# One product per rope unit: swapped halves copied crosswise on ScalarE, their table product on GpSimd

## The chip, the cores and the metric

The kernel runs on the eight cores of one Trainium2 chip. Two cores share one of four batches: the first computes positions 0 to 511, the second 512 to 1023, and both run the same program. There is no traffic between cores. The time is that of the slowest core, in microseconds (us) on the device.

Engine names below: PE is TensorE, DVE VectorE, ACT ScalarE, POOL GpSimd, SP SyncE. Each has its own queue of instructions, worked off in order; semaphores tie them together.

## What is computed

Four blocks, each on the layer norm of x and added to x: an attention block, a feed-forward block with ternary weights, an RWKV block, and the same feed-forward block again. The change touches the attention block alone, and in it the rotary embedding (rope) of the queries and keys:

```python
kv_c = x @ W_kv; kv_c = kv_c * rsqrt(mean(kv_c * kv_c) + EPS) * g_kv
q_c = x @ W_q
k_content, v, q_content = heads(kv_c @ W_kdec), heads(kv_c @ W_vdec), heads(q_c @ W_qdec)   # 16 heads of 8
q_rope, k_rope = heads(q_c @ W_qrope), heads(x @ W_krope)                                   # 16 heads of 32
def _apply_rope(x, cos, sin):
    x1, x2 = x[..., :16], x[..., 16:]
    return x * cos + concatenate([-x2, x1]) * sin
q, k = concatenate([q_content, q_rope]), concatenate([k_content, k_rope])
out = softmax(causal(q @ k.T / sqrt(40))) @ v @ W_o
```

x is 4 x 1024 x 128 in fp32.

## The kernel before

**Layout.** Activations lie transposed, features on partitions and 512 positions in a row. Each core holds keys and values of 1024 positions in two halves of 512 (k = 0 and 1) and queries for its own 512. The 16 heads are four groups (g) of four.

**Rope units.** A rope unit u is one group's 4 x 32 = 128 rope rows for one half, of the queries or of the keys: 16 units (12 to 15 are the queries of half 1; 8 to 11 the keys of half 1), taken in `UNIT_ORDER` 0, 1, 2, 3, 8, 4, 5, 9, 6, 10, 7, 11, 12, 13, 14, 15. The rows stand by number inside the head, so partitions 0 to 63 hold x1 of the four heads and 64 to 127 hold x2. The work of a unit:

- `rope_rows` on PE (L591 to L600) makes two products into two PSUM banks: "raw" (the rows) and "swapped" (the rows with halves exchanged, from the same weights begun 64 columns later; the weights hold 192 columns a group for that, `RW`, L70). Each is an fp32 product of 512 columns, two entries of the trace.
- On DVE, `raw_product` (L1021) multiplies raw by cos into `low`, and `swapped_product` (L1030) swapped by the signed sin into `high`. Tiles are `rope_f` (for units 9 and 10, slots of `probs`).
- `rope_sum` on POOL (L1222) adds the two.
- `rope_high` on ACT (L855) rounds the sum to fp32r, and `rope_rest` on DVE (L1036) takes what rounding left.
- For half 0, four `restack` products on PE (L602) with a picking matrix lay high and low parts into the score operand of each head, and `stacked` copies them out, three on ACT (L860), one on DVE (L1042). For half 1, `fill` on POOL (L1228) issues DMAs that do the same; for units 12 to 15 it also moves the content rows.

**Order.** `make_order` (L138) writes one list of jobs that all engines follow. Its `tick(t)` (L171) lays the jobs of a step of the rope stage: the rows of unit t, high and low of the unit before, the products of unit t, a fill of the unit before, and the restacks of the unit two before. `half_one` puts the latent products of half 1 between ticks (`turn`, `kv`, `qT`, `kvT`, `v`), and from the fifth tick on score `piece`s for the row maxima (PE L637, DVE L1058) go in. Units 13, 14 and 15 are laid among the score steps (PE L661, ACT L880), after the `pairs` mark. On POOL a unit's `rope_sum` stands at the place of `swapped_mul`, ahead of the fill of the unit before.

**Banks.** `place` (L276) gives a PSUM bank to each product: of the open banks (seven, then five, then three) the one longest unused whose reader has been emitted; if there is none it emits the reader early. `READ_BY` (L270) names the reader.

**Maxima.** When a stage's pieces are done, `maximum` transposes the row maxima, `split` on DVE writes `m_parts` (L1082), and SP moves them by small DMAs into a row of the queries (L1337); the first score step of that stage waits for them on PE (L652).

**Loads.** ACT's queue loads the constants, `w_early` in two parts (L930, L931: the second holds the rope weights and `w_o`) and a mask. SP loads x of half 0 and the tables of half 0, waits for the second part of `w_early` (L1355), then loads x and tables of half 1. The layer norm of half 1 (`ln pro1`, L977) stands on DVE ahead of the content differences (L1018) and the rest of unit 0.

Of the kernel before, what the change touches and what calls it, by code (L numbers as in the profile page):

```python
# [69 lines left out]
RW = P + P // 2  # L70
EARLY = dict(w_kv=KVR, w_q=QR, w_dec=P, w_vdec=P, w_qrope=G * RW, w_krope=G * RW, w_o=C)
# [58 lines left out]
def rows(u):  # L130
    return [("raw", u), ("swapped", u)]


def products(u):
    return [("raw_mul", u), ("swapped_mul", u)]


def make_order():  # L138
# [32 lines left out]
    def tick(t, *early):  # L171
# [19 lines left out]
        *rows(0), ("raw_mul", 0), ("kv_scale", 0), ("kvT", 0), ("swapped_mul", 0), ("kvT_copy", 0), *rows(1), ("ln", "pro1"),  # L191
# [79 lines left out]
    raw="raw_mul", swapped="swapped_mul", restack="stacked", turn="turned", qT="qT_copy", kv="kv_mean", kvT="kvT_copy", content="content_low",  # L271
    v="v_copy", maximum="split", out="normalise", heads="heads_copy", project="project_add", abs_sum="scales", hidden="gelu",
    ffn_out="ffn_add", rk="clamp", rv="kv_mul", rr="tanh", rwkv_out="rwkv_add")


def place(jobs):  # L276

    where, had, before = {}, [0] * NSHARED, None
    holds, open_ = [None] * NSHARED, range(NSHARED)
    last_use = [-1] * NSHARED
    order, emitted = [], set()

    def emit(job):
        nonlocal open_, before
        if job in emitted:
            return
        if job[0] in READ_BY:  # L290
            def is_free(b):
                return holds[b] is None or (READ_BY[holds[b][0]], *holds[b][1:]) in emitted
            oldest = sorted(open_, key=lambda b: last_use[b])
            bank = next((b for b in oldest if is_free(b)), oldest[0])
            if not is_free(bank):
                kind, *at = holds[bank]
                reader = (READ_BY[kind], *at)
                if kind == "content":
                    emit(("content_high", *at))
# [12 lines left out]

    for job in jobs:
        emit(job)
    return order, where, before
# [18 lines left out]
def build_program(nc, x, rope_table, k_rows, q_row, const, future, head_picks, early, late, w12, out):  # L334
    with ExitStack() as ctx:  # L335
# [116 lines left out]
        rope_low = sem("rope_low")  # L452
        a_full, max_done, max_joined, max_rounded = sem("a_full"), sem("max_done"), sem("max_joined"), sem("max_rounded")
# [79 lines left out]
        def _(pe):  # L533
# [57 lines left out]
            def rope_rows(kind, u):  # L591
# [3 lines left out]
                if u == 0 and kind == "raw":  # L595
                    pe.wait_ge(early_rope_in, 16)
                w, src = (w_qrope, qkvT[k][Q0:P, :]) if x_ == 0 else (w_krope, xT[k])
                ps = take(kind, u)
                start = g * RW + (P // 2 if kind == "swapped" else 0)
                give(nc.tensor.matmul(ps[:, :], w[:, start:start + P], src, start=True, stop=True), kind, u)  # L600
# [158 lines left out]
            for kind, *at in ORDER:  # L759
# [14 lines left out]
                elif kind in ("raw", "swapped"):  # L774
                    rope_rows(kind, *at)
# [30 lines left out]
        def _(act):  # L806
# [38 lines left out]
            def set_v(k):  # L845
# [7 lines left out]
                freed(ins, "v", k)  # L853

# [81 lines left out]
            for kind, *at in ORDER:  # L936
# [8 lines left out]
                elif kind == "v_copy":  # L945
                    set_v(*at)
                elif kind == "high":
# [22 lines left out]
        def _(dve):  # L970
# [50 lines left out]
            def raw_product(u):  # L1021
                cols = slice(u // MOVED * H, (u // MOVED + 1) * H)
                if u % MOVED == 0:
                    dve.wait_ge(table_in[u // MOVED], 16)
                ps = full(dve, "raw", u)
                slot_free(dve, u)
                high, low = rope_plain(u)
                freed(nc.vector.tensor_tensor(low, ps[:, :], table[:, 0, cols], ALU.mult), "raw", u)  # L1028

            def swapped_product(u):  # L1030
                cols = slice(u // MOVED * H, (u // MOVED + 1) * H)
                ps = full(dve, "swapped", u)
                high, low = rope_plain(u)
                freed(nc.vector.tensor_tensor(high, ps[:, :], table[:, 1, cols], ALU.mult), "swapped", u)  # L1034
# [125 lines left out]
            for kind, *at in ORDER:  # L1160
# [10 lines left out]
                elif kind == "raw_mul":  # L1171
                    raw_product(*at)
                elif kind == "swapped_mul":
                    swapped_product(*at)
# [36 lines left out]
        def _(pool):  # L1211
# [10 lines left out]
            def rope_sum(u):  # L1222
                high, low = rope_plain(u)
                read(pool, "raw", u)
                read(pool, "swapped", u)
# [73 lines left out]
            for kind, *at in ORDER:  # L1299
# [6 lines left out]
                elif kind == "swapped_mul":  # L1306
# [114 lines left out]
def rope_weights(w):  # L1421

    w = by_number(w, ROPE, HG).reshape(w.shape[0], G, P)
    return np.concatenate([w, w[:, :, 0:P // 2]], 2).reshape(w.shape[0], G * RW)
# [47 lines left out]
```

## Time and profile before

| | us |
|---|---|
| median of the runs shown (2 runs) | 351.51 |
| the profiled execution, its own time | 351.29 |
| its span on the slowest core (core 5) | 349.3 |
| spans of the eight cores | 340.4 to 349.3 |
| PE, DVE, ACT, POOL busy (core 5) | 294.4, 201.4, 148.8, 82.9 |

The profiled execution's time is its span and 2.0 us around it. In the rows, a line of the timeline begins with the start and the busy time in us, and ends with the idle time ahead of it and what ended that; a line of groups ends with busy us and mean ns. "Clock" is the granted TensorE clock as a share of 2.4 GHz: 1.00 is that, 0.50 is 1.2 GHz.

### The profile page before, as it was taken

To read this page: it belongs to the slowest core of one execution; us is meant where nothing else is said; L and a number is where in the kernel's file an instruction comes from. 1 tells how busy PE (TensorE), PEld (TensorE's weight loads), DVE (VectorE), ACT (ScalarE), POOL (GpSimd) and SP (SyncE) were. 2 spreads that over 40 slices of the span, in tenths; PEclk is the share of its full clock that TensorE was granted. 3 is DMA by queue.
4 is the path that set the end of the run, shared out by engine and by line. 5 is a ranking of instruction groups with operands and counts; after the bars stand their busy time and mean duration, and the time that the engine had idled before them with its cause. 6 is when DMAs were issued, how large, how long until landed. Compare 5 with 4: busy or idle time off the path is not lost. (4 is left out here: it accounts for less than half of the span.)

```text
span 349.3 us, 4960 instructions; the slowest of 8 cores (340.4 to 349.3 us)
## 1 busy us (share of the span) xinstructions
PE 294.4 (84%) x1684; PEld 177.0 (51%) x1684; DVE 201.4 (58%) x605; ACT 148.8 (43%) x291; POOL 82.9 (24%) x108
## 2 busy tenths in 40 slices
PE   0869997978994969998899999889799989958746
PEld 0425453534363435665565556555566555536535
DVE  3227466676364574676788792786783856121540
ACT  2123353333232023564465456344357556752611
POOL 4222162443070421550206910100000002000210
PEclk9995799897576595899999999999899999987976
DMA  6933544465273280995100000000000000000000
GB/s 148 198 39 67 75 77 55 66 97 84 28 106 33 44 94 1 120 128 67 59 6 0 4 0 2 0 1 2 1 4 0 3 0 3 2 1 0 0 18 15
DMA packets 6633, 14.37 MB, mean 41 GB/s; under 512 B 1706, under 2 KB 2602, under 8 KB 6602
## 3 DMA queue, kind: packets, MB, share of 16 engines
q0 software_dynamic: 3344, 8.43, 17.9%
q1 hardware_dynamic: 2688, 4.40, 7.3%
q10 hardware_dynamic: 576, 1.23, 1.2%
q8 instruction: 14, 0.23, 0.3%
q14 instruction: 11, 0.09, 0.1%
HBM read 4.22 MB, written 0.26 MB: 13 GB/s over the span
## 5 line engine op out<-in xcount | busy, mean ns | idle before, releaser
L880 ACT ACTIVATE probs<-b_ps 128x512 f32<-128x512 f32 (+1 forms) x160 | 86.4, 555 | 119.5 <-PE b_ps L666 65.3
L637 PE MATMUL a_ps<-k,q 121*128 121x512 f32 (+2 forms) x192 | 79.3, 444 | 11.0 <-DVE mx L1061 8.1
L1058 DVE CUSTOM_DVE_ANT_0 a_ps<-a_ps,future_strip 128x128 f32<-128x128 f32 (+3 forms) x128 | 62.2, 499 | 38.9 <-PE a_ps L637 38.0
L661 PE MATMUL b_ps<-q,k 123*128 123x256 f32 x320 | 74.1, 320 | 8.7 <-DMA q<-m_parts 8.2
L661 PEld LDWEIGHTS b_ps<-q,k 123*128 123x128 f32 x320 | 57.1, 204 | 24.8 <-DMA q<-m_parts 9.2
L637 PEld LDWEIGHTS a_ps<-k,q 121*128 121x128 f32 x192 | 37.2, 205 | 47.7 <-DVE mx L1061 19.9
L1061 DVE TENSOR_REDUCE mx<-a_ps 128x1 f32<-128x512 f32 x64 | 44.0, 687 | 23.6 <-PE a_ps L637 22.6
L685 PE MATMUL acc<-probs,v_all 128*32 128x256 f32 (+1 forms) x640 | 49.8, 385 | 0.0
L1216 POOL TENSOR_TENSOR rstd<-var_eps,half_neg 128x2 f32<-128x2 f32 (+1 forms) x10 | 8.3, 830 | 116.4 <-DVE var_eps L984 116.4
L1226 POOL TENSOR_TENSOR rope_f<-rope_f 128x512 f32<-128x512 f32 x14 | 17.8, 1271 | 73.9 <-DVE rope_f L1034 73.9
L666 PE MATMUL b_ps<-future_rows,ident_b 128*128 128x256 bf16 x64 | 19.5, 305 | 0.0
L685 PEld LDWEIGHTS acc<-probs,v_all 128*32 128x32 f32 x640 | 12.9, 110 | 11.2 <-issue 0.9
L1058 DVE DVE_READ_ACCUMULATOR2_ANT mx<- 128x1 f32 x128 | 18.0, 140 | 0.0
L552 PE MATMUL shared<-consts,xn 128*128 128x128 f32 x26 | 5.2, 313 | 12.6 <-DVE xn L994 12.6
L858 ACT ACTIVATE rope<-rope_f 128x512 fp32r<-128x512 f32 x14 | 8.8, 629 | 15.8 <-POOL rope_f L1226 15.6
L600 PE MATMUL shared<-qkvT,w_early 64*128 64x512 f32 x20 | 15.4, 899 | 0.0
L613 PE MATMUL shared<-rope,pick 128*96 128x512 f32 x38 | 13.6, 473 | 1.1 <-DVE probs L1028 1.1
L1040 DVE TENSOR_TENSOR rope<-rope_f,rope 128x512 fp32r<-128x512 f32 x14 | 9.6, 687 | 7.6 <-ACT rope L858 7.6
L613 PE MATMUL b_ps<-rope,pick 128*96 128x512 f32 x26 | 10.3, 510 | 4.2 <-issue 3.6
L977 DVE BATCH_NORM_STATS2 stats<-xs 128x6 f32<-128x128 f32 x28 | 6.4, 281 | 9.6 <-DMA xs<-x 9.5
L994 DVE TENSOR_SCALAR xn<-xs,mv,rstd 128x128 f32<-128x128 f32 x28 | 8.7, 363 | 4.5 <-POOL rstd L1216 4.5
L552 PEld LDWEIGHTS shared<-consts,xn 128*128 128x128 f32 x26 | 3.5, 158 | 13.9 <-issue 8.8
(202 smaller groups left out, 383.5 us busy)
## 6 DMA issues: line engine op xcount, KB each, us to landing
q<-rope POOLq DMA_DIRECT2D x12, 256.0 KB, 6.0
k<-rope POOLq DMA_DIRECT2D x6, 256.0 KB, 6.2
k<-probs POOLq DMA_DIRECT2D x6, 256.0 KB, 5.7
table<-rope_table SPq DMA_DIRECT2D x2, 512.0 KB, 11.5
w_early<-early ACTq DMA_DIRECT2D x1, 832.0 KB, 10.8
q<-cont SPq DMA_DIRECT2D x12, 64.0 KB
k<-cont SPq DMA_DIRECT2D x12, 64.0 KB
q<-cont POOLq DMA_DIRECT2D x12, 64.0 KB, 7.7
```

What stands on the lines that cost most here:

```text
L600: give(nc.tensor.matmul(ps[:, :], w[:, start:start + P], src, start=True, stop=True), kind, u)
L613: ins = nc.tensor.matmul(ps[0:3 * ROPE, :], pick[:, start:start + 3 * ROPE], part, start=n == 0, stop=n == 1)
L637: nc.tensor.matmul(a_ps[n % A_RING][:, 0:wide], q_stack[i // HB][0:FLAG_ROW + 1, HG * g + h, i % HB * P:(i % HB + 1) * P], k_stack[kh][0:F ...
L661: ins = nc.tensor.matmul(ps[:, hh * Q:(hh + 1) * Q], k_stack[j // HB][0:NROW, h, j % HB * P:(j % HB + 1) * P], q_stack[c * Q // H][0:NROW, ...
L666: ins = nc.tensor.matmul(blocks, ident_b[:], future_rows[:].unsqueeze(1).broadcast_to([P, 2, P]), start=False, stop=True)
L685: ins = nc.tensor.matmul(acc[32 * h:32 * h + VW, lo:Q], v_all[:, j, a:a + VW], row[:, h % 2 * Q + lo:(h % 2 + 1) * Q], start=(j == 0), sto ...
L858: nc.scalar.activation(high, low, ACT.Copy).then_inc(rope_rounded, 1)
L880: nc.scalar.activation(dst, src, ACT.Exp, scale=SCALE).then_inc(probs_ready, 1)
L1040: nc.vector.tensor_tensor(low, rope_plain(u)[1], high.bitcast(F32), ALU.subtract).then_inc(rope_low, 1)
L1058: ins = nc.vector.tensor_tensor_reduce(ps, ps, future_strip[:, H - width:H], 1.0, NEVER, ALU.add, ALU.max, accum_out=dst)
L1061: ins = nc.vector.tensor_reduce(dst, ps, AX.X, ALU.max)
L1226: nc.gpsimd.tensor_tensor(low, low, high, ALU.add).then_inc(rope_added, 1)
```

## The change

Only the raw rows are multiplied out on PE. ACT copies the two halves of the PSUM rows crosswise into `high` (two instructions over 64 partitions each). DVE multiplies the PSUM rows by cos as before, now after ACT's copies, since the bank has one releasing reader. POOL multiplies `high` by the signed sin in place, waits for that, and adds. The weights shrink from 192 to 128 columns a group, for queries and keys. The order and the banks come from the same rules, with one PSUM row set a unit. In the diff, `swap` is ACT's, `rotate` DVE's and `rope_sum` POOL's; the last now stands at the place of `rotate` in the order.

```diff
-RW = P + P // 2
-EARLY = dict(w_kv=KVR, w_q=QR, w_dec=P, w_vdec=P, w_qrope=G * RW, w_krope=G * RW, w_o=C)
+HALF = P // 2
+EARLY = dict(w_kv=KVR, w_q=QR, w_dec=P, w_vdec=P, w_qrope=G * P, w_krope=G * P, w_o=C)
 def rows(u):
-    return [("raw", u), ("swapped", u)]
+    return [("raw", u)]
 def products(u):
-    return [("raw_mul", u), ("swapped_mul", u)]
+    return [("swap", u), ("rotate", u)]
...
-        *rows(0), ("raw_mul", 0), ("kv_scale", 0), ("kvT", 0), ("swapped_mul", 0), ("kvT_copy", 0), *rows(1), ("ln", "pro1"),
+        *rows(0), ("swap", 0), ("rotate", 0), ("kv_scale", 0), ("kvT", 0), ("kvT_copy", 0), *rows(1), ("ln", "pro1"),
...
-    raw="raw_mul", swapped="swapped_mul", restack="stacked", turn="turned", qT="qT_copy", kv="kv_mean", kvT="kvT_copy", content="content_low",
+    raw="rotate", restack="stacked", turn="turned", qT="qT_copy", kv="kv_mean", kvT="kvT_copy", content="content_low",
+FIRST_READER = dict(content="content_high", raw="swap")
...
+            def swap(u):
+                ps = full(act, "raw", u)
+                slot_free(act, u)
+                high, low = rope_plain(u)
+                nc.scalar.activation(high[0:HALF, :], ps[HALF:P, :], ACT.Copy)
+                nc.scalar.activation(high[HALF:P, :], ps[0:HALF, :], ACT.Copy).then_inc(half_turned, 1)
...
-            def raw_product(u):
+            def rotate(u):
                 ps = full(dve, "raw", u)
                 slot_free(dve, u)
                 high, low = rope_plain(u)
+                dve.wait_ge(half_turned, TURN_OF[u] + 1)
                 freed(nc.vector.tensor_tensor(low, ps[:, :], table[:, 0, cols], ALU.mult), "raw", u)
-            def swapped_product(u):
-                ps = full(dve, "swapped", u)
-                freed(nc.vector.tensor_tensor(high, ps[:, :], table[:, 1, cols], ALU.mult), "swapped", u)
...
             def rope_sum(u):
+                if u % MOVED == 0:
+                    pool.wait_ge(table_in[u // MOVED], 16)
+                pool.wait_ge(half_turned, TURN_OF[u] + 1)
+                nc.gpsimd.tensor_tensor(high, high, table[:, 1, cols], ALU.mult).then_inc(rope_turned, 1)
+                pool.wait_ge(rope_turned, TURN_OF[u] + 1)
                 read(pool, "raw", u)
-                read(pool, "swapped", u)
                 nc.gpsimd.tensor_tensor(low, low, high, ALU.add).then_inc(rope_added, 1)
```

## Rows read from the trace of the kernel before

**Rows 1.** The page: busy time and instructions of each engine; granted clock in forty slices.

```profile
PE 294.4 (84%) x1684; PEld 177.0 (51%) x1684; DVE 201.4 (58%) x605; ACT 148.8 (43%) x291; POOL 82.9 (24%) x108
...
PEclk9995799897576595899999999999899999987976
```

**Rows 2.** The cores: span and mean granted clock of the slowest and the fastest.

```profile
core 5: 349.3 us, clock 0.888
core 6: 340.4 us, clock 0.915
```

**Rows 3.** Stretches of core 5: length, busy time by engine, clock, DMA share, GB/s.

```profile
26.00:39.00 13.00, 12.03 (x27) 6.75 (x28) 8.11 (x15) 4.63 (x11) 3.97 (x4) 0.50 0.41 69
...
59.50:62.50 3.00, 3.00 (x8) 1.44 (x6) 1.29 (x2) 1.20 (x2) 0.00 (x0) 0.52 0.00 0
...
84.00:100.00 16.00, 15.63 (x43) 7.68 (x42) 7.60 (x29) 3.46 (x7) 4.29 (x8) 0.50 0.45 71
...
108.00:120.00 12.00, 10.60 (x33) 6.05 (x33) 6.26 (x18) 2.48 (x5) 1.94 (x3) 0.50 0.01 1
```

**Rows 4.** Timeline of core 5: one tick of the rope stage, sum to sum.

```profile
53.72 1.27 POOL L1226 TENSOR_TENSOR rope_f<-rope_f 128x512 f32<-128x512 f32 x1 [2.16 <-DVE rope_f L1034]
...
55.02 0.63 ACT L858 ACTIVATE rope<-rope_f 128x512 fp32r<-128x512 f32 x1 [3.38 <-POOL rope_f L1226]
...
55.69 0.69 DVE L1040 TENSOR_TENSOR rope<-rope_f,rope 128x512 fp32r<-128x512 f32 x1 [1.48 <-ACT rope L858]
...
56.30 0.68 DVE L1028 TENSOR_TENSOR probs<-shared,table 128x512 f32<-128x512 f32 x1
56.90 0.68 DVE L1034 TENSOR_TENSOR probs<-b_ps,table 128x512 f32<-128x512 f32 x1
...
57.73 1.26 POOL L1226 TENSOR_TENSOR probs<-probs 128x512 f32<-128x512 f32 x1 [2.73 <-DVE probs L1034]
```

**Rows 5.** Timeline of core 5: first and last of the twelve sums of the stage counted.

```profile
28.21 1.27 POOL L1226 TENSOR_TENSOR rope_f<-rope_f 128x512 f32<-128x512 f32 x1 [2.04 <-DVE rope_f L1034]
...
81.68 1.26 POOL L1226 TENSOR_TENSOR rope_f<-rope_f 128x512 f32<-128x512 f32 x1 [2.73 <-DVE rope_f L1034]
```

**Rows 6.** Groups by form on ACT and POOL, and three copies in a row.

```profile
L832 ACT ACTIVATE qkvT<-b_ps 64x512 f32<-64x512 f32 x1 | 0.6, 593 | 1.0 <-PE b_ps L558 1.0
...
L836 ACT ACTIVATE qkvT<-b_ps,consts 32x512 f32<-32x512 f32 x2 | 1.4, 678 | 5.4 <-PE b_ps L573 5.4
...
L1226 POOL TENSOR_TENSOR rope_f<-rope_f 128x512 f32<-128x512 f32 x14 | 17.8, 1271 | 73.9 <-DVE rope_f L1034 73.9
...
L1285 POOL TENSOR_TENSOR table<-table,er 128x256 f32<-128x256 f32 x2 | 1.5, 726 | 0.2
...
79.63 1.64 ACT L864 ACTIVATE q<-shared 96x512 fp32r<-96x512 f32 x3
```

**Rows 7.** Timeline of core 5: unit 13 among the score steps.

```profile
91.60 3.78 PE L600 MATMUL shared<-qkvT,w_early 64*128 64x512 f32 x4
...
97.47 1.66 POOL L1236 DMA_DIRECT2D q<-rope  x3
...
109.40 0.80 PE L661 MATMUL b_ps<-q,k 123*128 123x256 f32 x2 [4.52 <-DMA q<-m_parts]
```

**Rows 8.** The loads: DVE's wait, the second weight load, and traffic from 7.5 to 12.5.

```profile
23.58 0.87 DVE L977 BATCH_NORM_STATS2 stats<-xs 128x6 f32<-128x128 f32 x4 [6.23 <-DMA xs<-x]
...
w_early<-early ACTq DMA_DIRECT2D x1, 832.0 KB, 10.8
...
DMA packets 647, 1.43 MB, mean 286 GB/s; under 512 B 139, under 2 KB 267, under 8 KB 646
```

**Rows 9.** Timeline of core 5: the same POOL power twice, and DVE beside the second.

```profile
13.47 1.04 POOL L1220 TENSOR_TENSOR kv_rms<-kv_mean,half_neg 128x4 f32<-128x4 f32 x1 [3.44 <-DVE kv_mean L1008]
...
46.56 0.69 DVE L1040 TENSOR_TENSOR rope<-rope_f,rope 128x512 fp32r<-128x512 f32 x1
...
46.70 1.43 POOL L1220 TENSOR_TENSOR kv_rms<-kv_mean,half_neg 128x4 f32<-128x4 f32 x1 [1.75 <-DVE kv_mean L1008]
```

More of the change, by code:

```diff
@@ L297, in emit @@
                 reader = (READ_BY[kind], *at)
-                if kind == "content":
-                    emit(("content_high", *at))
+                if kind in FIRST_READER:
+                    emit((FIRST_READER[kind], *at))
                 emit(reader)
@@ L452, in build_program @@
         rope_low = sem("rope_low")
+        half_turned, rope_turned = sem("half_turned"), sem("rope_turned")
         a_full, max_done, max_joined, max_rounded = sem("a_full"), sem("max_done"), sem("max_joined"), sem("max_rounded")
@@ L589, in values_of, with rope_rows @@
                 give(ins, "v", k)
-            def rope_rows(kind, u):
+            def rope_rows(u):
                 k, g, x_ = rope_unit(u)
                 read(pe, "qT" if x_ == 0 else "turn", k if x_ == 0 else f"pro{k}")
-                if u == 0 and kind == "raw":
+                if u == 0:
                     pe.wait_ge(early_rope_in, 16)
                 w, src = (w_qrope, qkvT[k][Q0:P, :]) if x_ == 0 else (w_krope, xT[k])
-                ps = take(kind, u)
-                start = g * RW + (P // 2 if kind == "swapped" else 0)
-                give(nc.tensor.matmul(ps[:, :], w[:, start:start + P], src, start=True, stop=True), kind, u)
+                ps = take("raw", u)
+                give(nc.tensor.matmul(ps[:, :], w[:, g * P:(g + 1) * P], src, start=True, stop=True), "raw", u)
             def restack(u, h):
@@ L773, in _ @@
                     values_of(*at)
-                elif kind in ("raw", "swapped"):
-                    rope_rows(kind, *at)
+                elif kind == "raw":
+                    rope_rows(*at)
                 elif kind == "restack":
@@ L946, in _ @@
                     set_v(*at)
+                elif kind == "swap":
+                    swap(*at)
                 elif kind == "high":
@@ L1170, in _ @@
                     content_low(*at)
[L1171 to L1174, printed above, removed]
+                elif kind == "rotate":
+                    rotate(*at)
                 elif kind == "low":
@@ L1305, in _ @@
                     kv_root(*at)
-                elif kind == "swapped_mul":
+                elif kind == "rotate":
                     rope_sum(*at)
@@ L1421, in rope_weights @@
 def rope_weights(w):
-    w = by_number(w, ROPE, HG).reshape(w.shape[0], G, P)
-    return np.concatenate([w, w[:, :, 0:P // 2]], 2).reshape(w.shape[0], G * RW)
+    return by_number(w, ROPE, HG)
 def kernel(L0_attn_a_x, L0_attn_a_W_kv, L0_attn_a_g_kv, L0_attn_a_W_kdec, L0_attn_a_W_vdec, L0_attn_a_W_q, L0_attn_a_W_qdec,
```

3 lines of the change are left out of this document (1 added, 2 removed).

## The prediction

> **What bounds the kernel now.** I read the page first. PE is busy 84% of the span, no other engine over 58%, and the granted clock falls in several slices [rows 1]. The view of the cores shows what that clock is worth: the slowest core ran at 0.888 and the fastest at 0.915, 8.9 us apart on the same program [rows 2]. The chain that ended last covers only the final 25 us, so it says nothing about the rope stage. I therefore cut core 5 into stretches. The clock is at its lower level, 1.2 GHz, around 26 to 39, 59.5 to 62.5, 84 to 100 and 108 to 120, and PE is busy in 88% or more of each: where the clock is low, PE is what is late [rows 3]. Ahead of each fall PE had stood wholly or partly.
>
> In the rope stage at full clock something else is late. The timeline of one tick shows a closed chain: the sum on POOL, rounding on ACT (+1.30), subtraction on DVE, two products on DVE, and the next sum 4.01 us after the first, with no engine waiting for PE [rows 4]. The twelve sums from unit 1 to unit 12 start between 28.21 and 81.68, so eleven ticks take 53.47 us, 4.86 on average [rows 5]. Four of them lie at that floor (3.98 to 4.01); the other seven (4.39 to 6.42) are held by PE, or by ACT's and DVE's queues where the latent products of half 1 stand between.
>
> **What the change costs and saves, part by part.**
>
> *The new chain.* After POOL's sum come ACT's rounding, then in ACT's queue the two crosswise copies of the next unit, then POOL's product and POOL's sum. No row shows a copy between partition halves. The nearest is a copy of 64 partitions, 0.593; the dearest small copy is 0.678; of three copies in a row each takes 0.55 [rows 6]. I take 1.1 for the two (bounds 1.1 and 1.36). POOL's sum takes 1.271, and its product has the same shape, so I take the same; its wait for its own result costs 0.1 (0.2 over two such pairs) [rows 6]. With 0.03 from POOL to ACT and 0.15 from DVE to POOL, taken for ACT to POOL too [rows 4], the floor becomes 0.03 + 0.63 + 1.1 + 0.15 + 1.27 + 0.1 + 1.27 = 4.55, against 4.01. DVE's subtraction and its one product lie beside this. DVE waits for the copies at `rotate`; behind it in its queue stand a piece, one stacked copy and a piece (some 1.7 us), and they fit beside POOL's 2.64. Behind ACT's copies stand three stacked copies, 1.64 [rows 6], which fit there too. A fill on POOL (1.66 [rows 7]) fits beside rounding and copies (1.9), but with 0.2 to spare.
>
> *PE.* A product less saves 1.0 us at full clock, 1.89 at half (half of the 3.78 in [rows 7]). It counts only where PE is late.
>
> *The stage.* I laid the eleven ticks with these durations (units 2, 3, 8, 4, 5, 9, 6, 10, 7, 11, 12; before to after): 4.0 to 4.5, 5.0 to 5.1, 6.4 to 6.5, 4.9 to 4.5, 5.1 to 4.5, 4.0 to 4.5, 6.4 to 5.9, 4.4 to 4.5, 4.0 to 4.9, 5.2 to 5.6, 4.0 to 4.6. Ticks at the floor lose half a microsecond. Those of 4, 5 and 6, in which PE's second product was late, gain. Those of 3 and 8 stay, since ACT's queue, with the values of half 0 or the turned rows ahead of `high`, holds them. The tick of 7 loses because ACT's copies of the values of half 1 stand ahead of rounding 10 and the longer chain follows. That of 11 loses because its rows, by the bank rules, still take the bank that the first `split` releases. Sum 55.2: **+1.7**. Bounds: all eleven at the new floor, 50.1, is -3.4; all eleven longer by 0.55 is +6.1.
>
> *The start.* DVE stands 6.23 us for x of half 1, and unit 0's rest and unit 1 wait behind that [rows 8]. In the wait ACT's copies of unit 0 and 1 cost nothing; only one product, not two, then follows on DVE. Unit 1's sum waits for POOL's power of half 1, its own product (1.27) and this: 27.6 instead of 28.21, **-0.6**. The load of x is issued when the second weight load has landed, and that shrinks by 256 KB of 832. At the traffic then, 286 GB/s [rows 8], that is 0.9 us: **-0.9**. If x came in no earlier it is 0; by the load's own 10.8 us for 832 KB [rows 8] it is -3.3. With the wait gone, the layer norm is late next, unchanged. If that cover went altogether, the copies of units 0 and 1 would cost 2.2.
>
> *The late units.* Unit 13 lies among score steps at half clock. From its rows' start to the fill behind it: 5.87 us [rows 7]. After: 1.89 on PE, 0.1, 1.1 on ACT, 0.15, 2.64 on POOL, again 5.88. The score step that waited for the maxima's DMA starts 11.9 us after the fill begins [rows 7], behind the fill's traffic. So the fill comes no earlier, the step neither, and PE's 1.89 turns into a longer wait. Unit 14 repeats the pattern with the same 5.87 and 11.9. Behind unit 15's fill no wait of this kind follows at once, only a shorter one later, behind the last fill: I take two thirds of 1.89, **-1.3**. Bounds for the three: -5.7 (all of PE's time counts) and +1.8 (each swap is held 0.6 by an exponential ahead of it on ACT).
>
> Nothing later changes. **Sum**: +1.7 - 0.6 - 0.9 - 1.3 = -1.1. From the profiled execution's own 351.29 (span 349.3 and 2.0 around it) that is 350.2; the median shown lies 0.2 above it, so I say **350.4**.
>
> **A page against it.** Rows first: POOL's small power took 1.04 us alone and 1.43 where DVE's subtraction of two SBUF tiles lay beside its start [rows 9]. The Trainium skill, "SBUF — State Buffer", section "Who interferes with whom", says that DVE and GpSimd share a pair of ports, held exclusively, and that a DVE instruction with two SBUF inputs contends with a GpSimd instruction that reads SBUF. This trace agrees, with that 0.39.
>
> **Rivals.**
>
> 1. *The port is paid for each tick.* The subtraction of a tick comes to lie beside POOL's product, and POOL takes 0.39 more [rows 9]. The floor is then 4.94; five ticks at 4.5 lengthen by 0.4 each and those at 4.6 and 4.9 another 0.4 together: +2.4, so 352.8. For it: POOL works twice as long in a tick. Against: by my layout the subtraction is over half a microsecond before POOL starts. That is the page's rule carried out as a mechanism here.
>
> 2. *The clock falls longer in the middle* (the slower side). Between the last restack of unit 4 and the turned kv of half 1, PE would stand some 4.5 us, as DVE's queue is no earlier and PE has less to do; before it stood two short times and had 3 us of low clock [rows 3]. Before the low stretch from 108 PE had stood 4.52 us [rows 7], and it covers the 12 us shown; the one from 84 covers 16 [rows 3]. A tick at half clock needs 1.89 for the rows, 3.8 for four restacks and 1.1 for two pieces, 6.8 instead of 4.55, so two more such ticks cost +4.5: 354.9. It decides where the low stretch outlasts the unit after the turned kv. Against: PE at half clock still hides under 6-us ticks.
>
> 3. *PE's time counts everywhere.* The slowest core is the one whose low stretches fall worst, and there a product less is worth 1.89. Ticks at the new floor -3.4, start -1.5, late units -5.7: -10.6, 340.9. Against: the fill's traffic in [rows 7].
>
> 4. *The change moves only a load that is hidden.* Without the 0.9: 351.3.
>
> **How the numbers follow.** Forecast 0.46; the hidden load 0.14; the port 0.12; the clock 0.15; PE everywhere 0.13. About 2% (7 us) is what a measurement of this kernel can tell from no change. Below 344.5 lies most of the third rival and little else: 0.12. Above 358.5 only the first two rivals together with a bad fall of the clock: 0.08. Within: 0.80. The range reaches up through rival 2 with rival 1's half on top, 356.5, and down to 344.0, a third of the way from rival 3 to the forecast, as which core is slowest hangs on where its low stretches fall.
>
> **What would show it.** Right: PE's rope products 32 instead of 64 entries; 32 copies of 0.55 to 0.6 on ACT; POOL's product 1.27, so floor ticks of 4.5 to 4.6; 5.9 from the late units' rows to the fill and 11.9 from there to the step, with a longer wait for the maxima's DMA; DVE's layer norm of half 1 near 22.7. Wrong: copies well above 0.68, POOL above 1.4 beside DVE, ticks below 4.5, a low stretch over 10 us from 57, or a step nearer than 11 us to its fill.

## The result, and the profile after

The kernel after takes 359.79 us (median of 11 runs, 358.27 to 362.53) against 351.47 for the kernel before (10 runs): a ratio of 1.0275, 95% interval 1.0229 to 1.0320. Timed once more, in another set of runs, it was 1.022 (1.0173 to 1.0268). The forecast of 350.4 and its range up to 356.5 missed it.

The page of the profile after, its slowest core: busy time by engine, granted clock in forty slices, and the first of the queues that load instructions.

```profile
PE 289.2 (81%) x1652; PEld 174.9 (49%) x1652; DVE 195.2 (55%) x589; ACT 167.2 (47%) x323; POOL 103.1 (29%) x124
...
PEclk9999899855557596998799989999999999985987
...
q8 instruction: 13, 0.21, 0.3%
```

The view of the cores: the slowest and the fastest.

```profile
core 2: 355.9 us, clock 0.871
...
core 6: 351.0 us, clock 0.883
```

PE lost 5 us of work [rows 1], ACT and POOL gained 18 and 20, and the clock fell on every core: the fastest core now is slower than the slowest was [rows 2]. Core 5 again, in the order of the prediction. First its stage, the first and last of the twelve sums, in the timeline:

```profile
29.50 1.28 POOL L1238 TENSOR_TENSOR rope_f<-rope_f 128x512 f32<-128x512 f32 x1
...
84.82 1.26 POOL L1238 TENSOR_TENSOR rope_f<-rope_f 128x512 f32<-128x512 f32 x1
```

The eleven ticks take 55.32, where they took 53.47 [rows 5]: +1.85. One tick at the floor, in the timeline of the same core, sum to sum:

```profile
52.47 1.29 POOL L1238 TENSOR_TENSOR rope_f<-rope_f 128x512 f32<-128x512 f32 x1
...
53.80 0.63 ACT L869 ACTIVATE rope<-rope_f 128x512 fp32r<-128x512 f32 x1 [2.76 <-POOL rope_f L1238]
54.45 0.59 ACT L863 ACTIVATE probs<-shared 64x512 f32<-64x512 f32 x1
...
55.05 0.59 ACT L864 ACTIVATE probs<-shared 64x512 f32<-64x512 f32 x1
...
55.72 1.26 POOL L1235 TENSOR_TENSOR probs<-probs,table 128x512 f32<-128x512 f32 x1 [1.96 <-ACT probs L864]
...
57.06 1.29 POOL L1238 TENSOR_TENSOR probs<-probs 128x512 f32<-128x512 f32 x1
```

It is the chain that was laid out: rounding, two copies, product, sum, 4.59 against 4.01 [rows 4]. So far the prediction holds. The fences that follow show what it didn't see, or had only as a rival. The start, core 5:

```profile
15.85 0.59 ACT L863 ACTIVATE rope_f<-a_ps 64x512 f32<-64x512 f32 x1 [1.41 <-PE a_ps L603]
16.46 0.59 ACT L864 ACTIVATE rope_f<-a_ps 64x512 f32<-64x512 f32 x1
17.18 0.69 DVE L1043 TENSOR_TENSOR rope_f<-a_ps,table 128x512 f32<-128x512 f32 x1 [4.09 <-ACT rope_f L864]
17.19 1.26 POOL L1235 TENSOR_TENSOR rope_f<-rope_f,table 128x512 f32<-128x512 f32 x1 [2.97 <-ACT rope_f L864]
17.79 0.81 DVE L1025 TENSOR_TENSOR kvn<-kvn,kv_rms 128x128 f32<-128x128 f32 x1
18.52 0.86 DVE L990 BATCH_NORM_STATS2 stats<-xs 128x6 f32<-128x128 f32 x4
...
18.66 1.04 PE L577 MATMUL a_ps<-consts,kvn 128*32 128x128 f32 x4 [2.84 <-DVE kvn L1025]
...
21.62 2.07 PE L585 MATMUL b_ps<-qkvT,w_early 32*128 32x512 f32 x2
...
23.62 2.07 PE L585 MATMUL shared<-qkvT,w_early 64*128 64x512 f32 x2
...
24.36 0.69 DVE L1031 TENSOR_TENSOR cont<-b_ps,cont 128x512 fp32r<-128x512 f32 x1 [4.36 <-ACT cont L846]
...
28.14 1.28 POOL L1235 TENSOR_TENSOR rope_f<-rope_f,table 128x512 f32<-128x512 f32 x1 [7.05 <-ACT rope_f L864]
```

`rotate(0)` waits for ACT's copies, and `kv_scale` (L1025), which feeds PE, stands behind it in DVE's queue. PE therefore stands 2.84 us, and the content products that follow (L585) take 2.07 for two entries, as long as two entries of 512 columns take where the clock reads 0.50 (L603 on core 0 at 95.17, shown further below). x of half 1, on which DVE stood 6.23 us before [rows 8], is there at 18.52 without a wait, where the prediction looked for the layer norm near 22.7; DVE now stands 4.36 for the content instead. Then, how x of half 0 lands (DVE's first layer norm), on core 1 and on core 0:

```profile
7.11 0.87 DVE L990 BATCH_NORM_STATS2 stats<-xs 128x6 f32<-128x128 f32 x4 [5.85 <-DMA xs<-x]
...
4.17 0.87 DVE L990 BATCH_NORM_STATS2 stats<-xs 128x6 f32<-128x128 f32 x4 [2.92 <-DMA xs<-x]
```

On cores 1, 2, 4 and 7, one of each pair, that load lands some 3 us later than on the others; in the profile before it begins at 4.30 to 4.79 on all eight. All of such a core's work starts 3 us late: unit 1's sum begins at 32.5 in the mean on these four and at 29.5 on the others, against 27.7 before.

In the stage PE stands once more, for the scaled kv of half 1 (L1025, L1012 before). Core 5 before, and after:

```profile
59.19 0.66 PE L573 MATMUL b_ps<-consts,kvn 128*32 128x128 f32 x4 [1.33 <-DVE kvn L1012]
```

```profile
58.55 1.04 PE L577 MATMUL shared<-consts,kvn 128*32 128x128 f32 x4 [4.89 <-DVE kvn L1025]
```

The wait is 1.32 to 1.34 on the eight cores before and 4.86 to 4.90 after. Within it the granted clock falls, and it then reads 0.50 for 3 to 7 us. The tick of 6, which lies there, takes 6.9 on all eight cores, against 6.1 in the mean before.

The table below cuts each profiled execution in three, by the starts of POOL's sums: to unit 1's sum, the eleven ticks, and the rest to the end; each number is the mean over the eight cores.

| | first sum | eleven ticks | rest | mean span | slowest | ratio (interval) |
|---|---|---|---|---|---|---|
| before | 27.7 | 51.2 | 266.3 | 345.2 | 349.3 | 1 |
| after | 31.0 | 55.7 | 267.1 | 353.8 | 355.9 | 1.0275 (1.0229 to 1.0320) |
| start alone | 29.3 | 48.5 | 266.2 | 344.0 | 345.6 | 0.991 (0.987 to 0.9951) |
| stage alone | 28.8 | 56.1 | 267.0 | 352.0 | 356.0 | 1.0124 (1.007 to 1.0178) |
| late units alone | 27.9 | 51.3 | 266.5 | 345.7 | 350.6 | 0.9981 (0.9936 to 1.0026) |

The stage costs 4.5 in the mean, not 1.85, because core 5 was not like the others: before, the eleven ticks took 53.6 and 53.5 on cores 0 and 5, 52.7 on core 1, but 49.0 to 51.1 on the other five. After, they take 55.3 to 56.2 on all. Tick by tick, in the mean over the cores: those of 2, 9, 7 and 12, at the floor before, lose 0.6 each, and those of 3 and 10 lose 0.3 and 0.2, in all 2.9; those of 6 and 11 lose 0.8 and 1.4; those of 8, 4 and 5 together gain 0.6.

### The profile page after: what moved, and what is told of

The parts are those of the page before. It is cut to its first block and busy times, and to the rows that moved or that the text cites. A ratio compares the mean times of both kernels' runs of the same rounds, so it can differ in the third digit from the quotient of the medians.

```text
span 355.9 us, 4928 instructions; the slowest of 8 cores (351.0 to 355.9 us)
## 1 busy us (share of the span) xinstructions
PE 289.2 (81%) x1652; PEld 174.9 (49%) x1652; DVE 195.2 (55%) x589; ACT 167.2 (47%) x323; POOL 103.1 (29%) x124
## 5 line engine op out<-in xcount | busy, mean ns | idle before, releaser
L640 PE MATMUL a_ps<-k,q 121*128 121x512 f32 (+2 forms) x192 | 81.6, 458 | 10.5 <-DVE mx L1070 7.5
L664 PE MATMUL b_ps<-q,k 123*128 123x256 f32 x320 | 74.6, 322 | 10.7 <-DMA q<-m_parts 10.2
L640 PEld LDWEIGHTS a_ps<-k,q 121*128 121x128 f32 x192 | 38.7, 214 | 48.7 <-DVE mx L1070 18.3
L1235 POOL TENSOR_TENSOR rope_f<-rope_f,table 128x512 f32<-128x512 f32 x14 | 17.8, 1270 | 62.7 <-ACT rope_f L864 62.6
L1043 DVE TENSOR_TENSOR rope_f<-shared,table 128x512 f32<-128x512 f32 x8 | 5.5, 692 | 10.6 <-ACT rope_f L864 10.6
L616 PEld LDWEIGHTS shared<-rope,pick 128*96 128x96 f32 x34 | 6.1, 196 | 8.9 <-issue 6.6
```

The source lines that it names most:

```text
L616: ins = nc.tensor.matmul(ps[0:3 * ROPE, :], pick[:, start:start + 3 * ROPE], part, start=n == 0, stop=n == 1)
L640: nc.tensor.matmul(a_ps[n % A_RING][:, 0:wide], q_stack[i // HB][0:FLAG_ROW + 1, HG * g + h, i % HB * P:(i % HB + 1) * P], k_stack[kh][0:F ...
L664: ins = nc.tensor.matmul(ps[:, hh * Q:(hh + 1) * Q], k_stack[j // HB][0:NROW, h, j % HB * P:(j % HB + 1) * P], q_stack[c * Q // H][0:NROW, ...
L1235: nc.gpsimd.tensor_tensor(high, high, table[:, 1, cols], ALU.mult).then_inc(rope_turned, 1)
```

## Experiments

### The parts of the change, each alone

Units outside the part named keep the two products and the 192 columns of weights; the counters of the copies run over the new units only.

```diff
+OLD = UNIT_ORDER[2:]   # start alone; (0, 1, 13, 14, 15): stage alone; UNIT_ORDER[:13]: late units alone
-    return [("raw", u)]
+    return [("raw", u), ("swapped", u)] if u in OLD else [("raw", u)]
-    return [("swap", u), ("rotate", u)]
+    return [("raw_mul", u), ("swapped_mul", u)] if u in OLD else [("swap", u), ("rotate", u)]
```

> Units 0 and 1 alone in the new form, the other fourteen with two products, the weights with 192 columns a group as before. Theory (parts add up: start +3.3, stage +4.4, late units about 0): the first sum of unit 1 at 30 to 31, the low passes of the content products back at 1.03 us each, the stage's eleven ticks as before, so a ratio of 1.007 to 1.012 to the kernel before. Rival (the prediction's own terms): the copies of units 0 and 1 cost nothing, the ratio is 0.997 to 1.000. Second rival (the parts work only together): start late, but the stage makes it up where PE was late, ratio 1.000 to 1.004.

> Units 2 to 12 (the eleven ticks counted) in the new form, units 0, 1 and 13 to 15 as before, weights of 192 columns a group. Theory (the stage's cost is the floor of 4.58 on all cores, where before seven of eight sat near 4.0): sums from unit 1 to unit 12 take 55 to 56 on every core, first sum as before at 25 to 29, ratio 1.010 to 1.015. Rival (the prediction's size, since the slowest core's ticks were mostly held by PE): ratio 1.003 to 1.006. Second rival (the low level of PE from the start was carried into the stage): eleven ticks of 52 to 53, ratio 1.000 to 1.005.

> Units 13, 14 and 15 alone in the new form, all else as before, weights of 192 columns a group. The prediction's term: -1.3, ratio 0.996, with 5.9 from the rows' start to the fill of units 13 and 14. Rival (the profile after, where the time from the sum of unit 12 to the end grew by 0.8): ratio 1.000 to 1.004. Second rival (PE's time counts there): -5.7, ratio 0.984.

The start alone comes out *below* the kernel before, 0.991, which none of the three theories had: its first sum is 1.6 late, and its ticks then take 48.0 to 48.2 on seven cores (51.05 on core 4). The stage alone costs what the theory of the floor says. The late units alone can't be told from no change; the interval holds the prediction's 0.996 and 1. The parts multiply to 1.001, the whole is 1.022 to 1.0275: they don't add up, and the table shows one reason. What the start gains, it gains by shorter ticks, and in the new stage no tick is shorter than 4.44: that of 5 takes 4.45, below the 4.5 that the prediction named as a sign against it, and the others at the floor 4.57 to 4.61.

### Why the start alone gains

The start alone, with `kv_scale` and `kvT` of half 0 laid ahead of the swap of unit 0:

```diff
-        *rows(0), ("swap", 0), ("rotate", 0), ("kv_scale", 0), ("kvT", 0), ("kvT_copy", 0), *rows(1), ("ln", "pro1"),
+        *rows(0), ("kv_scale", 0), ("kvT", 0), ("swap", 0), ("rotate", 0), ("kvT_copy", 0), *rows(1), ("ln", "pro1"),
```

> Units 0 and 1 alone in the new form, as in the run of the start alone (0.991), and kv_scale and kvT of half 0 ahead of the swap of unit 0. Theory (the start alone gains since PE, at its low level through the content products, doesn't stand in DVE's wait for x of half 1, and so has its full clock from 30 on): with kv_scale early PE is done by 20 to 22, stands for 2 us or more ahead of 26, and its clock falls at 26 to 39 as before; ticks of 3 and 8 at 5.0 and 6.4 on several cores, ratio 0.996 to 1.003. Rival (a product less in the start is what gains): first sum 1 to 2 earlier than in the start alone, ratio 0.984 to 0.991.

Measured 0.9987 (0.9935 to 1.0039), as the theory says; but the interval overlaps that of the start alone (0.987 to 0.9951), so the times don't tell the two apart for certain. The stretches 20 to 26 and 26 to 39 (busy time by engine, PE first, then the clock, DMA share and GB/s). The kernel before, core 5, whose second row is in [rows 3]:

```profile
20.00:26.00 6.00, 3.34 (x7) 0.97 (x6) 2.35 (x11) 1.71 (x3) 0.85 (x1) 0.96 0.13 27
```

The start alone, core 5:

```profile
20.00:26.00 6.00, 6.00 (x7) 1.49 (x6) 2.02 (x10) 1.43 (x4) 1.15 (x2) 0.50 0.12 26
26.00:39.00 13.00, 12.17 (x39) 6.41 (x38) 8.52 (x15) 7.81 (x18) 5.07 (x4) 0.85 0.39 65
```

With `kv_scale` early, core 4:

```profile
20.00:26.00 6.00, 2.37 (x6) 0.68 (x4) 2.36 (x11) 2.33 (x5) 1.13 (x2) 1.00 0.09 25
26.00:39.00 13.00, 10.96 (x24) 6.17 (x25) 8.68 (x14) 3.79 (x10) 4.61 (x5) 0.51 0.43 67
```

In the start alone PE is busy for all of 20 to 26 on all eight cores, in the slow passes that DVE's wait hides, and has a clock of 0.84 to 1.00 from 26 to 39. Before, PE stood 2.66 of the 6 us on core 5 and then had 0.50 where the ticks of 3 and 8 lie. With `kv_scale` early it stands again, cores 4 and 7 fall to 0.51 and 0.50, and their ticks of 3 and 8 take 5.6 and 6.2 to 6.8; the other six read 0.74 to 0.87, and their ticks of 3 take 4.1. The eleven ticks take 50.8 in the mean, against 48.5 in the start alone. So the theory fits, but standing does not always bring the fall: in the kernel before PE stood 2.2 of these 6 us on cores 6 and 7 as well, and there the clock from 26 to 39 was 0.87.

### kv_scale early in the kernel after, and the load

The same edit of the order on the kernel after; and once more with the weights back at 192 columns a group:

```diff
-EARLY = dict(w_kv=KVR, w_q=QR, w_dec=P, w_vdec=P, w_qrope=G * P, w_krope=G * P, w_o=C)
+EARLY = dict(w_kv=KVR, w_q=QR, w_dec=P, w_vdec=P, w_qrope=G * RW, w_krope=G * RW, w_o=C)
```

> The changed kernel, with the scaling of kv and its turn on PE laid ahead of unit 0's crosswise copies and product. Theory (the start): in the changed kernel PE stands 2.84 us for the scaled kv, because that waits on VectorE behind unit 0's product and this behind ScalarE's copies; PE then keeps the low level and the content products take 1.03 us a pass instead of 0.54. Here PE goes from unit 0's rows straight to the turned kv, the content passes come back to 0.54 to 0.6 and the sum of unit 1 starts 2.5 to 3 us earlier on the cores whose x came on time: 2 to 3 us faster than the changed kernel, about 1.02 of the kernel before. Rival (the start is late only because x lands later on some cores): content passes stay at 1.03, no gain beyond 0.5 us.

> The kernel after with kv_scale and kvT of half 0 ahead of the swap of unit 0 (as in the run before of that order, 1.014), and the weights padded back to 192 columns a group. Theory (the smaller load is worth nothing, since in the kernel after DVE waits for the content, not for x of half 1): ratio 1.012 to 1.016. Rival (the prediction's load term, 0.9 us): ratio 1.016 to 1.019. The late landing of x of half 0 on one core of each pair: if the size of the weights decides, layer norm of half 0 begins at 4.2 to 4.7 on all cores; if it is chance, it may stay at 7 on some.

Measured 1.014 (1.0086 to 1.0195) and 1.0174 (1.0132 to 1.0216). The start of the first, core 5:

```profile
15.28 0.29 DVE L1025 TENSOR_TENSOR kvn<-kvn,kv_rms 128x128 f32<-128x128 f32 x1 [1.16 <-POOL kv_rms L1227]
...
18.91 1.12 PE L585 MATMUL b_ps<-qkvT,w_early 32*128 32x512 f32 x2
...
19.96 1.12 PE L585 MATMUL shared<-qkvT,w_early 64*128 64x512 f32 x2
```

The content products are back at 1.12 for two entries and done by 21, not 25.7; mean first sum 28.0 in place of 31.0, eleven ticks 55.8 as in the kernel after. That wait behind `rotate(0)` is worth 0.8 to 1.3% of the whole, by which of the two measurements of the kernel after it is set against. The two weight sizes differ by 0.3% with intervals that overlap widely: 0.9 us for the load is neither shown nor excluded by the times. The traces do show the smaller load at work: with 192 columns DVE waits for x of half 1 on all eight cores, in every trace with weights of that size, with 128 on one to five of them. In this pair the layer norm of half 1 starts at 24.4 in the mean with 192 columns and at 21.9 with 128, unit 1's sum at 29.5 and 28.0.

### The chain of a tick

Three edits shorten it: `swap` laid ahead of `high` of the unit before (on the kernel after, and with `kv_scale` early); POOL's product moved to DVE; one of the two copies moved to DVE, ahead of its subtraction.

```diff
+        if u is not None:
+            out.append(("swap", u))
         if before is not None:
             out += [("high", before), ("low", before)]
-            out += products(u)
+            out.append(("rotate", u))
```

```diff
                 freed(nc.vector.tensor_tensor(low, ps[:, :], table[:, 0, cols], ALU.mult), "raw", u)
+                nc.vector.tensor_tensor(high, high, table[:, 1, cols], ALU.mult).then_inc(rope_turned, 1)
-                nc.gpsimd.tensor_tensor(high, high, table[:, 1, cols], ALU.mult).then_inc(rope_turned, 1)
```

```diff
-                nc.scalar.activation(high[HALF:P, :], ps[0:HALF, :], ACT.Copy).then_inc(half_turned, 1)
+                nc.vector.tensor_copy(high[HALF:P, :], ps[0:HALF, :]).then_inc(half_moved, 1)
```

> The changed kernel, with a unit's crosswise copies laid ahead of the rounding of the unit before in each tick, so that GpSimd's product no longer waits for that rounding. Theory (the stage's loss is the closed chain rounding, copies, product, sum): the floor of 4.6 goes, ticks are set by PE, VectorE or ScalarE at 3.5 to 4.3 us, eleven ticks come from 55.5 to 45 to 50 us, and the kernel is 5 to 8 us faster than the changed one, 1.00 to 1.015 of the one before. Rival (GpSimd's two products and the shared port are the bound, whatever the order): ticks at floor stay above 4.4 and the gain is under 1 us.

> Both orders changed: kv ahead of unit 0's copies, and each unit's copies ahead of the rounding of the unit before. Theory: the two gains add, 8 to 10 us below the changed kernel, 0.99 to 1.005 of the one before. Rival (what is given back early is lost at the fills and the maxima's transfers): the sum is under 5 us, 1.015 or more.

> The kernel after with kv_scale and kvT of half 0 ahead of the swap of unit 0 (1.014 by itself), and the product of the swapped rows by the sin on DVE behind its product by the cos; POOL only adds. Theory (the stage's cost is the new chain, floor 4.58): sum, rounding 0.63, two copies 1.1 to 1.2, DVE's product about 0.7, POOL's sum 1.27 and some 0.3 between them make a floor of 3.9 to 4.1, the stage 50 to 52, ratio 0.995 to 1.003. Rival (the stage is held by ACT, busy with 32 copies more, not by POOL's product): floor 4.4 or more, ratio 1.010 or above. Second rival (PE stands oftener with one product and its clock falls): floor near 4.0, but the ticks of 5, 6 and 11 grow to 6 to 8, ratio 1.005 to 1.012.

> The kernel after with kv_scale and kvT of half 0 ahead of the swap of unit 0, and the two crosswise copies shared: the lower half on ACT, the upper half on DVE ahead of its subtraction for the unit before. Theory (a tick is the sum of its chain): one copy of 0.59 less between rounding and product, floor 4.0 to 4.1, stage 51 to 53, ratio 1.000 to 1.006. Rival (as with the swap laid ahead of the rounding, the subtraction now stands behind a copy that waits for PE's rows): floor 4.0, but the ticks of 3, 8, 6, 10 and 11 longer by 0.5 to 2 each, ratio 1.012 or above.

*Swap ahead*: 1.0465 (1.0368 to 1.0563), with `kv_scale` early 1.035 (1.032 to 1.038). The floor fell to 3.8, and the kernel got slower all the same: the eleven ticks take 56.5 to 60.6 on the eight cores of the second. Core 5 of the first:

```profile
83.07 0.59 ACT L865 ACTIVATE rope_f<-shared 64x512 f32<-64x512 f32 x1 [4.88 <-PE shared L605]
...
84.95 1.21 DVE L1051 TENSOR_TENSOR rope<-rope_f,rope 128x512 fp32r<-128x512 f32 x1 [4.11 <-ACT rope L871]
```

A copy that waits for PE's rows now holds the rounding behind it, and with it subtraction, restacks and fill.

*Product on DVE*: 1.0131 (1.0058 to 1.0204), no better than `kv_scale` early by itself, floor 4.6 to 4.7. The expectation of 3.9 to 4.1 was a slip: DVE's product by the cos, until then beside the chain, stands ahead of the new one, and 0.69 + 0.68 is no less than POOL's 1.27. Core 6 (from sum to sum 4.64):

```profile
50.91 1.28 POOL L1234 TENSOR_TENSOR rope_f<-rope_f 128x512 f32<-128x512 f32 x1 [1.57 <-DVE rope_f L1044]
...
54.18 0.69 DVE L1043 TENSOR_TENSOR probs<-shared,table 128x512 f32<-128x512 f32 x1 [0.60 <-ACT probs L864]
54.78 0.68 DVE L1044 TENSOR_TENSOR probs<-probs,table 128x512 f32<-128x512 f32 x1
...
55.55 1.26 POOL L1234 TENSOR_TENSOR probs<-probs 128x512 f32<-128x512 f32 x1 [3.36 <-DVE probs L1044]
```

*Copies shared*: 1.0093 (1.0041 to 1.0145), between the two expectations; the interval overlaps that of `kv_scale` early alone (1.0086 to 1.0195). Core 5:

```profile
48.17 0.69 DVE L1042 COPY probs<-shared 64x512 f32<-64x512 f32 x1
48.17 1.28 POOL L1251 TENSOR_TENSOR rope_f<-rope_f 128x512 f32<-128x512 f32 x1
...
49.49 0.63 ACT L872 ACTIVATE rope<-rope_f 128x512 fp32r<-128x512 f32 x1 [3.27 <-POOL rope_f L1251]
50.03 0.58 ACT L867 ACTIVATE probs<-shared 64x512 f32<-64x512 f32 x1
...
50.68 1.29 POOL L1248 TENSOR_TENSOR probs<-probs,table 128x512 f32<-128x512 f32 x1 [1.22 <-ACT probs L867]
...
52.05 1.31 POOL L1251 TENSOR_TENSOR probs<-probs 128x512 f32<-128x512 f32 x1
```

Sum to sum 3.88, a copy (0.58) and 0.13 less than 4.59, and mean eleven ticks of 52.3 in place of 55.8 (51.2 to 55.1). So the chain sets the floor, and most of the stage's loss comes back with it. What doesn't come back are the ticks of 6 and 11, 6.9 and 6.6 to 7.1 as in the kernel after. That of 6 follows PE's wait for the scaled kv of half 1, which is still 4.25 here on core 5.

### PE's second product

The raw product issued twice, its first result overwritten, so that PE works as before the change.

```diff
+                nc.tensor.matmul(ps[:, :], w[:, g * P:(g + 1) * P], src, start=True, stop=True)
                 give(nc.tensor.matmul(ps[:, :], w[:, g * P:(g + 1) * P], src, start=True, stop=True), "raw", u)
```

> The changed kernel, with each unit's rope product issued twice on PE into the same bank, so that PE has the work of the kernel before and the chain on ScalarE and GpSimd is the changed one. Theory (the chain holds the stage): ticks stay at 4.6 on all cores and the time stays within 2 us of the changed kernel, so taking PE's product away bought nothing in the stage; the late units may cost up to 1.9 us each at half clock if PE is late there. Rival (it is PE's missing work that lets its clock fall): the low stretches get shorter and the kernel is 3 us or more faster than the changed one.

Measured 1.0485 (1.0434 to 1.0537), 2.1 to 2.7% above the kernel after, and that with x of half 0 on time on all eight cores. The floor stays 4.6; the ticks that PE holds grow (on core 5 those of 8, 6 and 11 to 7.2, 8.0 and 8.3). I had thought the second product hidden. In the new chain it costs 7 to 9 us by the ratios, and 11.5 in the mean span of the one trace: the first sum is 1.0 later, the eleven ticks take 5.1 more and the rest 5.5. The likely reason, not tested by itself, is that the copies that wait for the rows now stand ahead of more. Nor does PE's work bring its clock back: the cores read 0.860 to 0.887 with the second product and 0.869 to 0.885 without.

### The late x of half 0

Over all traces the late landing goes with one line of the page: 13 instruction loads on q8 wherever x is late on one core of each pair, 14 wherever it is on time. PE's program is shorter by 32 products and 32 weight loads after the change. Satisfied waits added to PE make it long again: 80 at its head, on the kernel after, and on the one with shared copies; 55 on the stage alone; and 40 at the head and 35 in two gaps near the end, so that PE's first rows aren't held back.

```diff
+            wait_more(80)   # calls of pe.wait_ge(set_up, 1); two calls are counted as one wait here
             pe.wait_ge(const_in, 16)
...
+                if (kind, *at) == ("rwkv_out", 2):
+                    wait_more(20)
+                elif (kind, *at) == ("turn", "ffn2_2"):
+                    wait_more(50)
```

> The kernel after, unchanged, for a second trace. In the first, x of half 0 came some 3 us late on one core of each pair (layer norm of half 0 at 7.1 to 7.8 in place of 4.2 to 4.7). If the build decides, it is late on four cores again; if chance does, on others or on none. The eleven ticks take 55 to 56.5 on every core in either case.

> The kernel after with 80 satisfied semaphore waits more at the head of PE's program, where PE stands until 8 anyway, so that PE's program is as long as before. In all traces so far with x of half 0 late on one core of each pair the page lists 13 instruction loads on q8, in all without it 14. Theory (the length of PE's program decides): 14 loads, layer norm of half 0 begins at 4 to 5 on all eight cores, first sums of unit 1 at 28 to 30, the slowest core 2 to 3.5 earlier, ratio 1.016 to 1.021 in place of 1.0275. Rival (coincidence, or something else in the build): late on four cores again, ratio 1.024 to 1.030.

> Units 2 to 12 alone in the new form (1.0124 without the pad, with x of half 0 late on four cores), and PE's program made as long as before by 55 satisfied waits at its head. Theory (length decides, and the late x was part of that 1.0124): x of half 0 on time on all cores, stage still 55 to 57 on every core, ratio 1.005 to 1.010. Rival (the late x costs nothing, since x of half 1 is what DVE waits for): x on time, ratio unchanged at 1.011 to 1.014. Second rival (coincidence): late on four cores again, ratio 1.011 to 1.014.

> The version with the crosswise copies shared between ACT and DVE and kv_scale early (1.0093, x of half 0 late on four cores), with 80 satisfied waits at the head of PE's program. Theory (length decides): x on time, ratio 0.998 to 1.004. Rival (coincidence): 1.006 to 1.013.

> The kernel after with 75 satisfied waits more on PE, 40 at the head (80 there had held the first rows back to 15.6 us from 14.0) and 35 in two gaps of PE's last 20 us. Theory (the late x of half 0 costs what it moves the late cores by): 14 instruction loads on q8, layer norm of half 0 at 4 to 5 and first rows at 13.6 to 14.5 on all cores, first sums 29 to 30, slowest core 2 to 3 earlier, ratio 0.5 to 0.9 per cent below that of the kernel after in this job. Rival (the late x is absorbed later, since other cores are as late by their clock): x on time, ratio within 0.4 per cent of the kernel after.

> The kernel after, unchanged, timed beside it: 1.023 to 1.032 by its first interval, x of half 0 late on one core of each pair. If the first measurement lay high, 1.018 to 1.023, as the padded version (1.017) and the single time of the second look (358.7 against 351.9) would have it.

In the second and third traces of the kernel after, x is late on cores 1, 2, 4, 6 and on 1, 3, 4, 6: other cores, but always one of each pair. In all four padded kernels it is on time on all eight, and so it is in the one with PE's second product, whose program has its length back by other means. The page of the kernel after, third trace, and of the padded one beside it:

```profile
q8 instruction: 13, 0.21, 0.3%
```

```profile
q8 instruction: 14, 0.23, 0.3%
```

That the length of PE's program decides is shown by the pads; by what way it reaches a load of SP's queue is not. What it costs is settled only roughly. In the three traces of the kernel after, the late cores end 3.5, 1.9 and 2.3 us behind the others in the mean. The ratios are 1.0171 (80 at the head; this pad ends late and holds the first rows back to 15.6), 1.0163 (40 and 35) against 1.022 beside it, 1.010 for the stage alone against 1.0124, 1.004 for the shared copies against 1.0093: each is 0.2 to 0.6% lower, or 1 to 2 us, and each interval overlaps its neighbour's (that of the first overlaps the second measurement of the kernel after, 1.0173 to 1.0268, and not the first). The last pad and the kernel after ran side by side: medians of 357.03 and 359.23 in six runs each, five of the six padded ones below the fastest of the others (357.65). The traces of that pair don't confirm it: the slowest core of the last pad has the same 355.6 as the kernel after beside it, with a first sum 1.2 earlier in the mean and a rest 2.0 longer, to which its 35 waits near the end may belong.

### The change without the stage

```diff
+OLD = UNIT_ORDER[2:13]
```

> Units 0, 1, 13, 14 and 15 in the new form, units 2 to 12 with two products: the change everywhere but in the stage. Theory (the parts add up where the stage keeps its floor of 4.0: start alone 0.991, late units alone 0.998): 14 instruction loads, ratio 0.986 to 0.991. Rival (the late units gain nothing): ratio 0.989 to 0.994.

Start and late units in the new form, the stage with two products: 0.9979 (0.9941 to 1.0016), and neither expectation holds. The start and the ticks are as in the start alone (29.4 and 48.8), the rest is 0.7 longer. The start alone, 349.0 us at 0.991, remains the only version whose interval lies below 1, and by less than the 2% that counts as faster; this run has the same start, and its interval holds 1, so the gain is not shown a second time.

## Why the prediction was wrong, point by point

- **The stage, +1.7.** The floor was forecast as 4.55 and is 4.59; on core 5 the sum is +1.85. That is partly luck, as errors cancel: the tick of 8 was to take 6.5 and takes 4.6, those of 6 and 11 were to take 5.9 and 5.6 and take 6.9 and 7.1. The step that failed is that one core's ticks stood for all: core 5 was slowest in large part because PE held its ticks (53.5 against 51.2 in the mean), so it had little to lose. Others that ran at the floor lost up to 6.5 (core 7, 49.0 to 55.5), and every core is now as slow. Worth +4.5 in the mean and 1.0 to 1.2% by itself. The new floor explains 2.9 of that; the ticks of 6 and 11, where rows come late from PE and copies, product and sum now follow them, 2.2.
- **The start, -0.6 and -0.9.** "In the wait ACT's copies of unit 0 and 1 cost nothing" looked at DVE's wait for x of half 1 and not at what stands behind `rotate(0)` in DVE's queue. There stood `kv_scale`, on which PE waits; PE's passes then stayed at 1.03 each, where they take 0.56 with `kv_scale` early, and the wait for x turned into a wait for the content. In place of -1.5 the first sum is 3.3 later. Of that 1.8 stands on the cores whose x of half 0 is on time too, near the 2.2 named for a lost cover, which got no chance of its own; the other 1.5 is the late x, 3.0 on four of eight cores. The load's 0.9 is not shown as time; in the traces the smaller load brings the layer norm of half 1 forward by 2.5 and the first sum by 1.5.
- **"Nothing later changes"** held for the rest within 0.8, late units included, but not for the opening: x of half 0 comes late on four cores, from a shorter program. No rival had it.
- **The late units, -1.3.** From unit 13's rows to its fill 5.95 (5.88 forecast) on all eight cores; but the step that was to keep its 11.9 behind the fill comes 11.1 after it on core 5, and 10.7 on the four even cores, nearer than the 11 that the prediction itself named as a sign against it. Core 0:

```profile
95.17 2.07 PE L603 MATMUL shared<-qkvT,w_early 64*128 64x512 f32 x2
...
101.12 1.68 POOL L1248 DMA_DIRECT2D q<-rope  x3
...
111.86 0.80 PE L664 MATMUL b_ps<-q,k 123*128 123x256 f32 x2 [4.05 <-DMA q<-m_parts]
```

  Its size can't be told from nothing, alone or with the start.
- **The rivals.** The port is not paid in the ticks: the subtraction lies over half a microsecond ahead of POOL's product, as the prediction held against this rival, and the product takes 1.27 in the mean of 14. It is paid in the opening, and by DVE: `kv_scale`, two SBUF tiles, takes 0.81 beside the product in place of 0.29. The Trainium skill, "SBUF — State Buffer", section "Who interferes with whom", says that the order of issue decides which engine blocks; here POOL had begun first (17.19 against 17.79), and the trace agrees. The clock in the middle (354.9) came nearest in size, and its condition came true: PE stood 4.9 ahead of the turned kv of half 1, where it named some 4.5 (4.89 on core 5 in the stage alone too, 1.33 in the start alone). But the low stretch stayed under the 10 us named, the tick of 10 stays at 4.6, and what it can have cost is about the 1.0 by which the tick of 6 missed its forecast; it has a part in the stage's loss and is not the whole. PE's time does count where it is added, as the doubled product shows; taken away, it bought nothing at the floor, which the longer chain sets.

Of the 8.6 us by which the mean span grew, 4.5 is the stage (2.9 in ticks at or near the floor, 2.2 in those of 6 and 11, less 0.6 in the others), 3.3 the start (1.8 `kv_scale`, 1.5 the late x, by unit 1's sum), 0.8 the rest. What the late x adds to the slowest core's time stays open within 1 to 2 us, and whether the rows of 6 and 11 can be had earlier was not tried.

## What to carry to other kernels

Work out a change to a chain on the cores that run at its floor, too, and not only on the slowest, which is the slowest since something else holds it. Where a change puts a wait on an engine, go through the queue behind it for the small instruction that feeds another engine, even when a long idle time seems to cover it: here the scaling of kv stood there twice, and PE waited 2.84 for it in the start and 4.89 in the stage. Less work on PE is not a gain in itself: where it stood longer in the stage its clock fell to 0.50, and in the start alone, as far as two runs with overlapping intervals show it, slow work done in a wait went with a higher clock in the ticks that followed.

## What the runs showed of the hardware

- A longer or shorter program on PE moves the landing of another queue's load: 13 or 14 instruction loads on q8, and x of half 0 some 3 us late on one core of each pair, or on none.
- DVE's operations on two SBUF tiles stretch beside POOL's product or sum: 0.29 to 0.81 for the 128x128 scaling in the start of the kernel after (1.00 beside the sum at 57.06), 0.69 to 1.21 for the subtraction in the kernel with the swap ahead.
- In the opening the granted clock can read 1.00 while passes of 512 columns take 1.03 each (core 5 of the kernel after, 21.62 to 25.7), as long as where it reads 0.50: there the passes say more than the clock's row.
